# Edge softmax of a graph layer: the edge weights are also written to a PSUM bank and read there

**Trace summary.** How to read it: one execution, slowest core, us unless ns; L and a number is a source line. 1 busy time by engine, 2 the same in 40 slices (tenths; PEclk the granted TensorE clock), 3 DMA queues, 4 the chain that set the end, 5 groups by cost and what they waited for, 6 DMA issues and landing times. The chain is left out here.

```text
span 2919.2 us, 34544 instructions
## 1 busy us (share of the span) xinstructions
PE 2157.2 (74%) x9997; PEld 1663.8 (57%) x9997; DVE 1680.7 (58%) x4678; ACT 1185.4 (41%) x3151; POOL 2025.6 (69%) x2060
## 2 busy tenths in 40 slices
PE   0275482277766678999999997788877766899993
PEld 0054361144444347878888876455554545688882
DVE  8937899366678875110010026788886767333337
ACT  0111353255555532222222213799954444244442
POOL 4777777677777766777777533777777772777761
PEclk9996555588888977999999998899988786899996
DMA  2020000533333341366666633222222251211111
GB/s 65 2 63 2 6 3 2 194 105 105 104 104 102 103 94 38 117 176 198 196 191 194 194 103 102 51 54 53 53 52 52 52 48 9 54 35 36 17 19 46
DMA packets 173390, 233.34 MB, mean 80 GB/s; under 512 B 59819, under 2 KB 136622, under 8 KB 172206
## 3 DMA queue, kind: packets, MB, share of 16 engines
q0 software_dynamic: 73664, 103.00, 15.9%
q1 hardware_dynamic: 96888, 118.21, 13.2%
q10 hardware_dynamic: 2678, 10.29, 0.9%
HBM read 192.31 MB, written 39.04 MB: 79 GB/s over the span
## 5 line engine op out<-in xcount | busy, mean ns | idle before, releaser
L831 POOL DMA_INDIRECT slots_gnn<-rec_gnn,slot_row_gnn x782 | 770.6, 985 | 286.0 <-issue 232.0
L2359 POOL DMA_INDIRECT arena<-table,rec_gnn x440 | 458.1, 1041 | 161.9 <-issue 124.3
L1222 POOL DMA_INDIRECT rows_gnn<-support,xT x416 | 401.8, 966 | 132.6 <-issue 110.9
L1266 PE MATMUL banks<-rows_gnn,one_hot 128*128 128x256 f32 x832 | 303.4, 479 | 203.5 <-DMA rows_gnn<-support,xT 178.7
L1266 PEld LDWEIGHTS banks<-rows_gnn,one_hot 128*128 128x128 f32 x832 | 159.2, 224 | 331.3 <-DMA rows_gnn<-support,xT 194.3
L2931 POOL DMA_INDIRECT source_rows<-table_g,source_router x256 | 245.1, 957 | 78.0 <-issue 64.9
L2457 PE MATMUL banks<-weighted,one_hot 128*128 128x260 f32 x880 | 264.9, 453 | 3.1 <-DVE weighted L2554 2.7
L1871 ACT ACTIVATE hidden_private<-banks,b_private 128x256 f32<-128x256 f32 x256 | 107.5, 471 | 354.3 <-PE banks L1829 354.3
L1829 PE MATMUL banks<-slot_xT,w_private 128*128 128x256 f32 x1024 | 228.2, 381 | 1.7 <-DVE slot_xT L1885 1.7
L1841 PE MATMUL banks<-w_private,hidden_private 128*128 128x256 f32 x1024 | 226.1, 379 | 0.0
L2457 PEld LDWEIGHTS banks<-weighted,one_hot 128*128 128x128 f32 x880 | 186.0, 221 | 60.2 <-issue 25.4
(11 more groups left out here) (558 smaller groups left out, 3954.7 us busy)
## 6 DMA issues: line engine op xcount, KB each, us to landing
w_private<-in_w1p SPq DMA_DIRECT2D x32, 1024.0 KB
w_private<-in_w2p SPq DMA_DIRECT2D x32, 1024.0 KB, 7.2
slots_gnn<-rec_gnn,slot_row_gnn POOLq DMA_INDIRECT x782, 2.1
slot_x<-zero_rows ACTq DMA_DIRECT2D x8, 1024.0 KB, 11.3
slot_rows<-slot_x SPq DMA_DIRECT2D x32, 256.0 KB, 7.3
slot_y<-slot_out SPq DMA_DIRECT2D x32, 256.0 KB, 2.2
arena<-table,rec_gnn POOLq DMA_INDIRECT x440, 2.6
rows_gnn<-support,xT POOLq DMA_INDIRECT x416, 2.8
```

The lines of the kernel that those rows point to most:

```text
L831: pool.indirect_dma_start(e.slots, bass.IndirectOffsetOnAxis(e.rows[:, j:j + 1], 0), e.rec[:, j, :], None)\
L1222: pool.indirect_dma_start(e.rows_in[:, k, :], None, table, bass.IndirectOffsetOnAxis(row, 0))\
L1266: mm = pe.matmul(bank_of(k // per), hot[:, k, :], e.rows_in[:, row, :], start=k % per == 0, stop=k % per == per - 1)
L2359: pool.indirect_dma_start(c.raw[:, t % RAW_RING, :], None, c.table1, bass.IndirectOffsetOnAxis(row, 0))\
```

**Starting point.**

- median of 3 runs: 2923.36 us
- profiled execution: 2920.98 us, span 2919.2 us
- busy, share of the span: PE 74%, weight loads 57%, DVE 58%, ACT 41%, POOL 69%
- the stage's gathers (POOL, line 2359): 440, from 1815.6 to 2406.2 us
- the stage, 1900 to 2000 us, of 100 us: PE 84.70, DVE 87.85, ACT 93.06, POOL 76.95
- the stage, 2200 to 2300 us, of 100 us: PE 72.94, DVE 71.19, ACT 48.23, POOL 77.76

**Reference program.**

```python
h_fwd = h @ W_forward.T
h_rev = h @ W_reverse.T
src, dst = (adj[0], adj[1])
messages = h_fwd[src] * direction[:, 0:1] + h_rev[src] * direction[:, 1:2]
scores = jnp.einsum('ef,hf->eh', messages, attn_forward[0])
scores = jax.nn.leaky_relu(scores, negative_slope=0.2)
exp_scores = jnp.exp(scores - scores.max(axis=0, keepdims=True))
sum_exp = jax.ops.segment_sum(exp_scores, dst, num_segments=N)
norm = exp_scores / (sum_exp[dst] + 1e-10)
outs = [jax.ops.segment_sum(messages * norm[:, hd:hd + 1], dst, num_segments=N) for hd in range(H)]
out = jnp.stack(outs, axis=1)
```

**Change tried.** ScalarE takes the exponential twice: of the 8 x 4 weights into bank 4 of PSUM, and of all 9 x 4 values into a new SBUF tile. VectorE's products of rows and weights read the weights in PSUM; ScalarE's products and the rescaling read the new tile. In the shift, the two copies of the new maximum now stand ahead of the subtraction, which waits for them.

```diff
--- before.py
+++ after.py
@@ -2366,6 +2366,7 @@
     hot = c.sb(ctx, "one_hot1", [P, RING, P])
     val = c.sb(ctx, "weighted1", [P, RING, HEADS1, FEAT + 1])
     prob = c.sb(ctx, "edge_weight", [P, 2, RING + 1, HEADS1])
+    kept = c.sb(ctx, "edge_weight_kept", [P, 2, RING + 1, HEADS1])
     top = c.sb(ctx, "score_top", [P, HEADS1])
     top4 = c.sb(ctx, "score_max", [HEADS1, 1])
     diag = c.sb(ctx, "score_diag", [HEADS1, HEADS1])
@@ -2395,6 +2396,8 @@
     top_room = c.bank[0:HEADS1, 4, 0:P]
     spread_room = c.bank[:, 4, P:P + HEADS1]
     slots = lambda i: slice(i % ring_rounds * RING, i % ring_rounds * RING + RING)
+    weight_room = c.bank[:, 4, 2 * P:2 * P + RING * HEADS1].rearrange("p (t h) -> p t h", h=HEADS1)
+    exped_there = c.sem(ctx, "edge_weights_in_psum")
 
     @block.scalar
     def _(act):
@@ -2408,7 +2411,8 @@
 
         def exps(i):
             act.wait_ge(shifted, i + 1)
-            act.activation(prob[:, i % 2, :, :], prob[:, i % 2, :, :], ACT.Exp).then_inc(exped, 1)
+            act.activation(weight_room, prob[:, i % 2, 0:RING, :], ACT.Exp).then_inc(exped_there, 1)
+            act.activation(kept[:, i % 2, :, :], prob[:, i % 2, :, :], ACT.Exp).then_inc(exped, 1)
 
         reverse(0)
         exps(0)
@@ -2425,7 +2429,7 @@
                 for k in range(HALF * h + BY_DVE[h], HALF * h + HALF):
                     m = c.raw[:, i % ring_rounds * RING + k, 0:FEAT + 1]
                     for hd in range(HEADS1):
-                        op = act.activation(val[:, k, hd, :], m, ACT.Copy, scale=prob[:, i % 2, k, hd:hd + 1])
+                        op = act.activation(val[:, k, hd, :], m, ACT.Copy, scale=kept[:, i % 2, k, hd:hd + 1])
                 op.then_inc(val_act, 1)
             if i < T:
                 mix.take(act, i, 0)
@@ -2535,10 +2539,11 @@
         def shift(i):
             dve.wait_ge(spread, i + 1)
             p = prob[:, i % 2, :, :]
+            mark(dve.tensor_copy(prob[:, (i + 1) % 2, RING, :], spread_room))
+            copied = mark(dve.tensor_copy(tops[:, :, i], spread_room))
+            dve.wait_ge(step, copied)
             dve.tensor_tensor(p, p, c.bank[:, 4:5, P:P + HEADS1].to_broadcast([P, RING + 1, HEADS1]), ALU.subtract)\
                 .then_inc(shifted, 1)
-            mark(dve.tensor_copy(prob[:, (i + 1) % 2, RING, :], spread_room))
-            return mark(dve.tensor_copy(tops[:, :, i], spread_room))
 
         def one_hots(i, h):
             if i:
@@ -2546,11 +2551,11 @@
             one_hots_of_half(dve, c, e, hot, i, h).then_inc(hot_ready, 1)
 
         def weigh(i, h):
-            dve.wait_ge(exped, i + 1)
+            dve.wait_ge(exped_there, i + 1)
             at, shape = HALF * h, [P, BY_DVE[h], HEADS1, FEAT + 1]
             first = i % ring_rounds * RING + at
             m = c.raw[:, first:first + BY_DVE[h], 0:FEAT + 1].rearrange("p t (o f) -> p t o f", o=1).to_broadcast(shape)
-            w = prob[:, i % 2, at:at + BY_DVE[h], :].rearrange("p t (h o) -> p t h o", o=1).to_broadcast(shape)
+            w = weight_room[:, at:at + BY_DVE[h], :].rearrange("p t (h o) -> p t h o", o=1).to_broadcast(shape)
             dve.tensor_tensor(val[:, at:at + BY_DVE[h], :, :], m, w, ALU.mult).then_inc(val_dve, 1)
 
         def tile_of(i, g):
@@ -2559,8 +2564,9 @@
 
         def rescale(i):
             x = tile_of(i, 0).rearrange("p (h f) -> p h f", f=FEAT + 1)
-            f = prob[:, i % 2, RING, :].rearrange("p (h o) -> p h o", o=1).to_broadcast([P, HEADS1, FEAT + 1])
+            f = kept[:, i % 2, RING, :].rearrange("p (h o) -> p h o", o=1).to_broadcast([P, HEADS1, FEAT + 1])
             dve.wait_ge(step, ch.n)
+            dve.wait_ge(exped, i + 1)
             mark(dve.tensor_tensor(x, x, f, ALU.mult))
 
         def add_half(i, h):
```

**After the run.** About level: a run takes 0.46% less time than it did.

The changed kernel takes 2907.6 us (median of 9 runs, 2902.18 to 2911.07), against 2919.95 us for the kernel before in the runs beside it (10 runs). The ratio is 0.9954, 95% interval 0.9944 to 0.9964: faster by 13.4 us by the ratio (0.0046 x 2919.95), with 10.5 to 16.4 us inside the interval; the two medians lie 12.35 us apart. The profiled span went from 2919.2 to 2903.4 us.

A forecast was written before the change was run, and what follows sets the result against it. GpSimd, issuing 440 gathers, was taken to set the pace. The weight products' share of the gather delay, 17 us, would be saved, with 5 us taken off: predicted 2911 us, range 2899 to 2924.

The forecast's parts named there:

- The rule of the delay: GpSimd's gathers starting in a VectorE product of two SBUF operands end late; weights read in PSUM stop that.
- The size: By length squared, a round's two weight products carry some 40% of about 42 us of gather delay: 17 us.
- The 5 us taken off: Remaining products may meet gathers elsewhere, and consumers fall behind a faster GpSimd and catch up later: 5 us less gain.
- What was added costs nothing: ScalarE's second exponential, about 0.23 us a round, and two small copies before the subtraction stay off GpSimd's chain.
- The strongest way to the other side: ScalarE bounds the 25 mixer rounds, losing 0.4 us each; PSUM reads still delay gathers: 2932 us; slower overall given 0.13.

**Why the prediction was right.**

**The main cause.** While VectorE runs an elementwise product of two SBUF operands, a gather (the indirect DMA that fetches one tile's rows) that GpSimd starts meanwhile ends late. GpSimd issues the stage's 440 gathers back to back, with 0.30 us between them, and the other engines follow it: the chain of waits at the stage's end goes through its last gather. With the weights read from PSUM the two products of a round no longer hold the gathers up: the gathers' busy sum fell from 458.1 to 440.2 us, and the kernel's time by 13.4 us (ratio 0.9954). With the same kernel's weights put back into an SBUF tile, and nothing else changed, the gathers took 455.5 us and the kernel 0.9991 of the kernel before (0.9981 to 1.0). With only the 2-tile product's weights put back, gathers were late behind that product (24 gathers, 5.4 us) and not behind the 3-tile one that still read PSUM (45 gathers, 0.3 us).

**The rule of the delay: right.** The prediction had read from two pairs of instructions that a gather is late when it starts inside such a product, and not when it starts inside one with a PSUM operand. Over all gathers before, 61 started in a weights' product and were 19.2 us late together; 57 started in sums with a PSUM operand and were 0.04 us late together. The rule holds for every late gather: all 147 that were late by over 0.02 us before, and all 85 after, had started in an instruction with two SBUF operands, and were late by what was left of it less 0.11 to 0.13 us (0.61 us left gave 0.48, 0.35 left gave 0.22). What the prediction did not have is an exception: in the kernel before, 21 gathers started within 0.02 us of such an instruction's start, with 0.46 to 0.76 us of it ahead, and none was late; four that started in a product on 4 partitions, 0.07 us into its 0.27 us, were not either. Nor was any gather delayed by a product that begins after it. The Trainium skill, "SBUF — State Buffer", section "Who interferes with whom", says: "A DVE instruction with two SBUF inputs contends with a GpSimd instruction that reads SBUF". By that rule these gathers should wait, and the traces agree: each takes its row numbers from an SBUF tile (`rec_gnn` in the rows). That it is this read that waits was not tried apart. The same section adds that an instruction with at most one SBUF input, outside the modes that use two ports, does not contend; the traces agree here too, with 25 gathers that started in a one-operand reduction and 57 in sums with one SBUF operand, none of them late by over 0.02 us.

**The size: right.** The prediction weighed the products by the square of their length, which gave the weights' two 40% of about 42 us of delay, 17 us. They carried 19.2 of 43.8 us, 44%, and the net saving was 17.9 us: what moved among the other instructions (the forward product 1.3 us more, the sum of both directions 0.8 us less) is small. With 5 us taken off, the forecast was 12 us less than before, against 13.4 us by the ratio; its 2911 us was counted from 2923.36 us, while the kernel before took 2919.95 us in the runs beside the changed one, which took 2907.6 us.

**The 5 us taken off: the size was near, its reason was wrong.** The prediction let the consumers fall behind a faster GpSimd and give back some of the gain. They do fall behind and catch up, and the chain at the stage's end shows no cost of it. In the mixer rounds (2 to 26) a round took 10.94 us before and 10.86 us after, where the prediction had read 10.76, and eight gathers 10.67 and 10.46 us; GpSimd never waited for them, as no gap between two gathers is over 0.32 us in either trace: the ring of 72 tiles took the difference. In rounds 28 to 52 a round went from 10.71 to 10.17 us and eight gathers from 10.83 to 10.38 us, so the consumers are the faster ones there, and ScalarE still waits 80.7 us in total for gathered rows (108.2 us before). Of the gap in the traces, 17.9 us saved and 14.7 us seen at the landing of the last rows, 1.2 us is the stage's later start, 0.3 us the last gather's own delay before, which its start does not show, and 1.7 us its landing, 13.55 against 11.87 us, with the DMA engines' share at 0.50 instead of 0.39 between 2300 and 2400 us. Which transfers it shared the engines with was not tried. So the 5 us came near the real gap by luck. The whole spans of these two profiles lie 15.8 us apart; the difference to the 13.4 us of all runs is not explained.

**What was added costs nothing: right.** The second exponential (216 ns a round) and the copies ahead of the subtraction are off GpSimd's chain, and ScalarE's idle time takes the exponential. With the second exponential and the copies kept and only the weights back in SBUF, the kernel took 0.9991 of the kernel before. With two further exponentials a round the kernel took 0.9959 of the kernel before, and the mixer rounds grew by 0.06 us.

The strongest way to the other side that the prediction named was 2932 us: PSUM reads that delay gathers as before, and a ScalarE that becomes the bound in the mixer rounds. Neither came: 68 gathers started in products with PSUM weights and were 0.1 us late together, and the mixer rounds got 0.08 us shorter.

**What to carry to other kernels.**

Where GpSimd issues indirect DMAs back to back and sets the pace, look at VectorE's instructions with two SBUF inputs that run at the same time: each gather that started in one here was late by nearly all that was left of it, unless both began within 0.02 us. Giving one input another home, here PSUM, written by an engine with time to spare, removes the delay without making VectorE's instruction faster. The mean of the gathers against their median (1.041 and 0.945 us, some 42 us over 440 gathers) shows the most there is to win, and how often gathers meet each instruction shows where.

**What the runs showed of the hardware.**

- Lateness is decided at the gather's start. Before the change, products with two SBUF operands cost gathers that started in them 0.11 to 0.35 us each on average, by kind, and the 152 that started in no VectorE instruction were 0.2 us late in all. Where a gather and a one-hot compare began within 0.02 us, the gather took its 0.94 us and the compare 0.74 instead of 0.68 us.
- Gathers and rounds keep in step over several rounds: in the kernel before, the same gather of a round met the 3-tile product 0.39 to 0.40 us before its end at 2023.85, 2034.62, 2056.68, 2067.45 and 2078.21 us. So a delay that is removed moves the others, by several us in all: the one-hot compare's share was 10.3 us before and 10.2 us after, 6.2 us with the weights put back into SBUF and 7.0 us with only the 2-tile product's put back. A forecast from lengths gets the sum and not each share.
- An exponential of 32 columns into PSUM took 193 ns, the same into an SBUF tile 222 ns (the run with the weights put back). The Trainium skill, "ScalarE: Activation LUTs", section "Step-by-step: what each stage is for", calls PSUM the lower-latency destination for ScalarE; the 29 ns agree.
